# Maxima of two heads by one pair of 32-row products and one reduction, in the second attention of a four-stage kernel

## What was changed

The maxima come from the high halves alone, straight from where the rotated q and k are kept. A product now takes 32 rows, which hold two heads of 16 channels; a copy of q with the other head of each two set to zero (two copies, made by ScalarE with a scale of 0 or 1 for each partition) picks the head. Two such products, of heads e and e + 2 of the group, go to different rows of the array and to two banks, and one VectorE instruction reduces both banks. The banks of maxima fall from three to two, those of scores grow from three to four. The high halves and the copies of q are held twice, by the parity of the batch; the wait for the stacked halves goes from the first product of maxima of a batch to its first product of scores.

```diff
--- before.py
+++ after.py
@@ -790,7 +790,7 @@
     GROUPS = 2 * B
     AT_VALUES, AT_OUT = 3, 29
     AT_TRANSPOSE, AT_ROWS = 2, 4
-    BANKS = 3
+    BANKS = 4
     AT_TILES = {12: 0, 15: 1, 18: 2, 21: 3}
     with ExitStack() as ctx:
         sb = lambda n, s, t: ctx.enter_context(nc.sbuf_tensor("a1_" + n, s, t))
@@ -799,18 +799,19 @@
         w_h, w_l = sb("w_h", [P, 5, P], F16), sb("w_l", [P, 5, P], F16)
         w_raw = sb("w_raw", [P, 5, P], F32)
         wo = sb("wo", [P, 2, P], F32)
-        vecs = sb("vecs", [P, 5], F32)
+        vecs = sb("vecs", [P, 7], F32)
         bv = sb("bv", [P, P], F32)
         cos, sin = sb("cos", [P, D], F32), sb("sin", [P, D], F32)
         ident32 = sb("ident32", [P, P], F32)
         rot_a, rot_b = sb("rot_a", [P, 2, D], F32), sb("rot_b", [P, 2, D], F32)
-        qk_h, qk_l = sb("qk_h", [P, 2, D], F16), sb("qk_l", [P, 2, D], F16)
+        qk_h, qk_l = sb("qk_h", [P, 2, 2, D], F16), sb("qk_l", [P, 2, D], F16)
+        q_own = sb("q_own", [P, 2, 2, D], F16)
         q_st, k_st = sb("q_st", [P, RING, H, D], F16), sb("k_st", [P, RING, H, D], F16)
         values = sb("values", [P, 2, KD, H, M], F32)
         ctx_in, xn = sb("ctx_in", [P, D], F32), sb("xn", [P, D], F32)
         xh, xl = sb("xh", [P, D], F16), sb("xl", [P, D], F16)
         ch, cl = sb("ch", [P, D], F16), sb("cl", [P, D], F16)
-        negmax = sb("negmax", [P, 2, KD * HG], F32)
+        negmax = sb("negmax", [P, 2, HG, KD], F32)
         max_rows = sb("max_rows", [KD * HG, 2, P], F16)
         probs = sb("probs", [P, 3, HG, D], F32)
         plain = sb("plain", [P, 2, D], F32)
@@ -820,7 +821,7 @@
         halves_d = nc.dram_tensor("a1_dram_halves", (2, 4, P, D), F16, kind="Internal").ap()
         sums_d = nc.dram_tensor("a1_dram_sums", (2, HG, D), F32, kind="Internal").ap()
         inverse_d = nc.dram_tensor("a1_dram_inverse", (2, HG, D), F32, kind="Internal").ap()
-        ps_max, ps_st = ps("ps_max", [P, BANKS, D]), ps("ps_st", [P, BANKS, D])
+        ps_max, ps_st = ps("ps_max", [P, 2, D]), ps("ps_st", [P, BANKS, D])
         ps_o, ps_misc = ps("ps_o", [P, D]), ps("ps_misc", [P, D])
         ps_rows = ps_misc[0:KD * HG, 0:P]
         (ctx_loaded, bias_set, normed, in_high, inputs_split, projected, rot_step, rotated, evac_high, lows, ring_set, ones_set,
@@ -839,7 +840,7 @@
             nc, semaphores, "a1_", [(d[n], w_raw[:, k, :], w_h[:, k, :], w_l[:, k, :]) for k, n in enumerate(NAMES)],
             [(ident32[:, :], d["ident"]), (wo[:, :, :], d["wo1T"].rearrange("(k p) n -> p k n", p=P)), (cos[:, :], d["cos"]), (sin[:, :], d["sin"]),
              (bv[:, :], d["bv1"].to_broadcast([P, P]))]
-            + [(vecs[:, n:n + 1], d[name]) for n, name in enumerate(["bq1", "bq1p", "bk1", "bk1p", "bo1"])],
+            + [(vecs[:, n:n + 1], d[name]) for n, name in enumerate(["bq1", "bq1p", "bk1", "bk1p", "bo1"])] + [(vecs[:, 5:7], d["parity"])],
             first_context,
             [(words(k_st[:, 0:2, :, :]), 0, 0), (values[:, :, :, :, DH1:M].rearrange("p a k h n -> p (a k h) n"), WS, 0), (inverse[:, :, :], 0.0, 0)],
             [(words(q_st[:, 0:2, :, :]), 0, 0), (words(k_st[MR:MR + 1, 0:2, :, :]), 0x54005400, 1)], stats, mv, rstd[:, :, 0])
@@ -857,7 +858,7 @@
             def spill(n, m):
                 need(sp, lows, 2 * n + m + 1)
                 need(sp, stacked[m], 48 * (n - 1))
-                sp.dma_start(halves_d[n % 2, 2 * m, :, :], qk_h[:, m, :]).then_inc(spilled[m], 16)
+                sp.dma_start(halves_d[n % 2, 2 * m, :, :], qk_h[:, n % 2, m, :]).then_inc(spilled[m], 16)
                 sp.dma_start(halves_d[n % 2, 2 * m + 1, :, :], qk_l[:, m, :]).then_inc(spilled[m], 16)
 
             def stack(n, m):
@@ -946,7 +947,7 @@
             def rotated_lows(n, m):
                 need(pool, evac_high, 2 * n + m + 1)
                 need(pool, spilled[m], 32 * n)
-                pool.tensor_tensor(qk_l[:, m, :], rot_a[:, m, :], qk_h[:, m, :], ALU.subtract).then_inc(lows, 1)
+                pool.tensor_tensor(qk_l[:, m, :], rot_a[:, m, :], qk_h[:, n % 2, m, :], ALU.subtract).then_inc(lows, 1)
 
             def normalise(g):
                 pool.wait_ge(inverse_in, 16 * HG * (g + 1))
@@ -989,34 +990,40 @@
                                               True, True)
                 last.then_inc(projected, 1)
 
-            def max_product(i):
-                n, g, t, hh = i // STEPS, i // 16, i % 16 // HG, i % HG
+            def max_products(i):
+
+                n, g, t, e = i // STEPS, i // 16, i % 16 // HG, i % HG // 2
                 if i % STEPS == 0:
-                    for m in range(2):
-                        pe.wait_ge(stacked[m], 48 * (n + 1))
-                need(pe, maxed, i - BANKS + 1)
-                h = HG * (g % 2) + hh
-                nc.tensor.matmul(ps_max[:, i % BANKS, :], q_st[0:MR, n % RING, h, P * t:P * t + P], k_st[0:MR, n % RING, h, :],
-                                 start=True, stop=True).then_inc(max_scores, 1)
+                    pe.wait_ge(evac_high, 2 * n + 2)
+                need(pe, maxed, i // 2)
+                for c in range(2):
+                    at = DH1 * HG * (g % 2) + M * c
+                    rows = slice(at, at + M)
+                    last = nc.tensor.matmul(ps_max[:, c, :], q_own[rows, n % 2, e, P * t:P * t + P], qk_h[rows, n % 2, 1, :], start=True, stop=True)
+                last.then_inc(max_scores, 1)
 
             def transpose_maxima(g):
                 n = (g - 1) // 2
-                pe.wait_ge(maxed, 16 * g + 16)
+                pe.wait_ge(maxed, 8 * g + 8)
                 need(pe, maxrow, g)
                 if g % 2 == 1:
                     need(pe, v_sum, min(B, n + 2))
                     need(pe, residual, n - 1)
                 elif g > 0:
                     need(pe, rot_step, 4 * min(B, n + 3))
-                nc.tensor.transpose(ps_rows, negmax[:, g % 2, :], ident32[:, :]).then_inc(tposed, 1)
+                nc.tensor.transpose(ps_rows, negmax[:, g % 2, :, :].rearrange("p h t -> p (h t)"), ident32[:, :]).then_inc(tposed, 1)
 
             def max_step(i):
-                max_product(i)
+                if i % 2 == 0:
+                    max_products(i)
                 if i % 16 == AT_TRANSPOSE and i > 16:
                     transpose_maxima(i // 16 - 1)
 
             def score_product(s):
                 n, g, j, hh = s // STEPS, s // 16, s % 16 // HG, s % HG
+                if s % STEPS == 0:
+                    for m in range(2):
+                        pe.wait_ge(stacked[m], 48 * (n + 1))
                 if s % 16 == 0:
                     pe.wait_ge(rows_in, 16 * (g + 1))
                 if s == 2 * STEPS:
@@ -1091,12 +1098,19 @@
 
             def rotated_high(n, m):
                 need(act, rotated, 2 * n + m + 1)
-                need(act, spilled[m], 32 * n)
-                act.activation(qk_h[:, m, :], rot_a[:, m, :], ACT.Copy).then_inc(evac_high, 1)
+                need(act, spilled[m], 32 * (n - 1))
+                need(act, max_scores, STEPS // 2 * (n - 1))
+                if m == 0:
+                    for e in range(2):
+                        act.activation(q_own[:, n % 2, e, :], rot_a[:, 0, :], ACT.Copy, scale=vecs[:, 5 + e:6 + e])
+                act.activation(qk_h[:, n % 2, m, :], rot_a[:, m, :], ACT.Copy).then_inc(evac_high, 1)
 
             def place_maxima(g):
                 n, heads = g // 2, slice(HG * (g % 2), HG * (g % 2) + HG)
                 act.wait_ge(maxrow, g + 1)
+                need(act, scores, STEPS * (n - RING + 1))
+                if g == 4:
+                    act.wait_ge(ring_set, 1)
                 act.dma_start(q_st[MR:MR + 1, n % RING, heads, :], max_rows[:, g % 2, :]).then_inc(rows_in, 16)
 
             def exponential(s):
@@ -1150,12 +1164,11 @@
                                   bv[:, :].rearrange("p (h d) -> p h d", h=H).unsqueeze(1).to_broadcast([P, KD, H, DH1]), ALU.add).then_inc(v_sum, 1)
 
             def maxima(i):
-                g = i // 16
-                dve.wait_ge(max_scores, i + 1)
+                g, t, e = i // 16, i % 16 // HG, i % HG // 2
+                dve.wait_ge(max_scores, i // 2 + 1)
                 if i % 16 == 0:
                     need(dve, tposed, g - 1)
-                at = KD * (i % HG) + i % 16 // HG
-                dve.tensor_reduce(negmax[:, g % 2, at:at + 1], ps_max[:, i % BANKS, :], AX.X, ALU.max, negate=True).then_inc(maxed, 1)
+                dve.tensor_reduce(negmax[:, g % 2, e:e + 3:2, t], ps_max[:, :, :], AX.X, ALU.max, negate=True).then_inc(maxed, 1)
 
             def keep_rows(g):
                 dve.wait_ge(tposed, g + 1)
@@ -1165,7 +1178,8 @@
             def max_step(i):
                 if i % 16 == AT_ROWS and i > 16:
                     keep_rows(i // 16 - 1)
-                maxima(i)
+                if i % 2 == 0:
+                    maxima(i)
 
             def invert(g):
                 dve.wait_ge(compact_in, 16 * (g + 1))
@@ -2729,6 +2743,7 @@
```

(1 more changed line is left out.)

## What the kernel has to compute

```python
q = split_heads(_proj(x, Wq, bq))          # 8 heads x 512 positions x 16 channels
k = split_heads(_proj(c, Wk, bk))
v = split_heads(_proj(c, Wv, bv))
q = _apply_rotary(q_emb, q)
k = _apply_rotary(k_emb, k)
scores = jnp.einsum('bhtc,bhsc->bhts', q, k) / math.sqrt(K_CH)
p_attn = jax.nn.softmax(scores, axis=-1)
out = jnp.einsum('bhts,bhsc->bhtc', p_attn, v)
out = out.transpose(0, 1, 3, 2).reshape(b, N_HEADS * K_CH, t_t)
return _proj(out, Wo, bo)
```

## Baseline

| | us |
|---|---|
| median of 3 runs | 2341.35 |
| range of the runs | 2341.17 to 2341.49 |
| the profiled execution, its own time | 2344.23 |
| the profiled execution, its span | 2342.4 |
| TensorE busy over the span | 2002.7 |
| VectorE busy over the span | 1519.6 |
| ScalarE busy over the span | 1272.8 |
| GpSimd busy over the span | 1344.5 |
| first and last start of a product of maxima of the second attention | 1270.3 and 1775.2 |

### One profiled run, no edit

How to read it: one execution, slowest core, us unless ns; L and a number is a source line. 1 busy time by engine, 2 the same in 40 slices (tenths; PEclk the granted TensorE clock), 3 DMA queues, 4 the chain that set the end, 5 groups by cost and what they waited for, 6 DMA issues and landing times. The chain is left out here.

```text
span 2342.4 us, 35447 instructions
## 1 busy us (share of the span) xinstructions
PE 2002.7 (85%) x12000; PEld 776.3 (33%) x12000; DVE 1519.6 (65%) x2412; ACT 1272.8 (54%) x1901; POOL 1344.5 (57%) x887
## 2 busy tenths in 40 slices
PE   3999999999999966999884898998996539999970
PEld 1222222222222222444441222232321535666640
DVE  5555555555555557676556777877873876777758
ACT  2576666687777554554421665666665424545520
POOL 2687878887888754666704222232321657888850
PEclk8999999999999988999995999999998559999985
DMA  3122222122222047000003133322330236777738
GB/s 104 33 66 74 68 69 65 43 69 74 64 69 60 20 120 204 1 1 1 1 1 78 38 61 63 65 49 57 61 60 13 74 95 192 218 231 219 231 129 344
DMA packets 164968, 204.19 MB, mean 87 GB/s; under 512 B 40892, under 2 KB 112956, under 8 KB 162632
## 3 DMA queue, kind: packets, MB, share of 16 engines
q1 hardware_dynamic: 143832, 163.27, 25.0%
q0 software_dynamic: 15360, 33.60, 4.6%
q10 hardware_dynamic: 5616, 5.32, 0.7%
HBM read 158.75 MB, written 59.85 MB: 93 GB/s over the span
## 5 line engine op out<-in xcount | busy, mean ns | idle before, releaser
L700 DVE TENSOR_REDUCE a_negmax<-a_ps_max 128x2 f32<-128x1024 f32 x256 | 312.1, 1219 | 213.4 <-PE a_ps_max L477 213.4
L1158 DVE TENSOR_REDUCE a_negmax<-a_ps_max 128x1 f32<-128x512 f32 x512 | 328.3, 680 | 104.6 <-PE a_ps_max L999 104.0
L1105 ACT ACTIVATE a_probs<-a_ps_st 128x512 f32<-128x512 f32 x512 | 276.4, 597 | 166.5 <-PE a_ps_st L1026 166.3
L618 ACT ACTIVATE a_probs<-a_ps_st 128x1024 f32<-128x1024 f32 x256 | 262.4, 1025 | 163.9 <-PE a_ps_st L497 163.9
L430 POOL TENSOR_TENSOR a_added_up<-a_added_up,a_probs 128x1024 f32<-128x1024 f32 x128 | 301.7, 2357 | 10.1 <-ACT a_probs L618 7.8
L508 PE MATMUL a_ps_o<-a_probs,a_values 128*64 128x512 f32 x1024 | 276.2, 618 | 0.0
L430 POOL TENSOR_TENSOR a_added_up<-a_probs 128x1024 f32<-128x1024 f32 x64 | 150.5, 2352 | 152.6 <-ACT a_probs L618 152.5
L999 PE MATMUL a_ps_max<-a_k_st,a_q_st 96*128 96x512 f16 x512 | 204.2, 400 | 32.2 <-issue 27.2
L1026 PE MATMUL a_ps_st<-a_q_st,a_k_st 97*128 97x512 f16 x512 | 198.1, 391 | 1.4 <-ACT a_probs L1105 1.3
L43 PE MATMUL s_gu<-s_xT,m_gu_h 128*128 128x384 f16 x768 | 188.5, 328 | 1.9 <-DVE s_xT L2352 1.9
L954 POOL TENSOR_TENSOR a_heads_out<-a_plain,a_inverse 128x512 f32<-128x512 f32 x32 | 40.8, 1275 | 252.3 <-DMA a_inverse<-a_dram_inverse 252.3
(11 more groups left out here) (451 smaller groups left out, 4378.7 us busy)
## 6 DMA issues: line engine op xcount, KB each, us to landing
m_raw<-in_guT SPq DMA_DIRECT2D x32, 768.0 KB, 4.8
m_y_tok<-f_nothing SPq DMA_DIRECT2D x16, 1024.0 KB, 10.1
c_yg<-m_y_tok SPq DMA_DIRECT2D x16, 1024.0 KB, 8.0
a_inverse<-a_dram_inverse SPq DMA_DIRECT2D x124, 128.0 KB, 3.0
a_ctx_in<-in_ctx SPq DMA_DIRECT2D x32, 256.0 KB, 3.2
a_w_raw<-in_wgT SPq DMA_DIRECT2D x32, 256.0 KB, 3.0
a_w_raw<-in_wuT SPq DMA_DIRECT2D x32, 256.0 KB, 3.1
a_w_raw<-in_wdT SPq DMA_DIRECT2D x32, 256.0 KB, 2.8
```

What stands on the lines that cost most here:

```text
L618: act.activation(probs[:, s % RING, :, :], ps_st[:, :, :], ACT.Exp).then_inc(exped, 1)
L700: dve.tensor_reduce(negmax[:, v % 2, :, i % KD], ps_max[:, :, :], AX.X, ALU.max, negate=True).then_inc(maxed, 1)
L1105: act.activation(probs[:, s // HG % 3, s % HG, :], ps_st[:, s % BANKS, :], ACT.Exp, scale=DH1 ** -0.5).then_inc(exped, 1)
L1158: dve.tensor_reduce(negmax[:, g % 2, at:at + 1], ps_max[:, i % BANKS, :], AX.X, ALU.max, negate=True).then_inc(maxed, 1)
```

## Measured

Run time went up by 3.6%.

| | median, us | runs | ratio to before (95% interval) |
|---|---|---|---|
| before | 2341.42 | 4, 2341.17 to 2345.44 | |
| with the change | 2426.49 | 4, 2417.54 to 2437.72 | 1.0362 (1.0314 to 1.0409) |

What follows compares the result with a forecast made beforehand. TensorE's order of work was taken to bind, at 32.8 us a batch; a 27.5 us loop plus 3 to 4 gave about 31, saving about 27 us over 16 batches, the start cancelling: 2315 us, 8 in 10 between 2288 and 2345.

Steps and rivals of the forecast that it cites:

- The loop of pair, reduction and next pair takes 1.72 us: Second attention, maxima banks: 0.42 us to the reduction's start, 1.23 reducing, 0.07 handing back; 27.5 us a batch.
- What comes on top of the 27.5 us of 16 such loops is 3 to 4 us a batch: VectorE's other instructions and TensorE's long pieces, after overlap, add 3 to 4 us, making a batch about 31 us.
- The strongest way to the other side: Loop without overlap with VectorE's other work or TensorE's long pieces: a batch takes 33.5 us, the kernel ends at 2353.
- 256 pairs in place of 512 products take 54 us off TensorE: Maxima products on TensorE: a pair takes one product's pitch, 0.21 us, as in the first attention; about 54 us less.
- VectorE gains 16 us: Maxima reductions on VectorE: 512 at 0.64 us become 256 at 1.22 us, 16 us gained.
- A fourth bank of scores eases the wait for exponentials: Score banks: a fourth eases TensorE's waits on ScalarE, 59.4 us in the 440 us stretch; no saving stated.
- ScalarE has room for two more copies: ScalarE takes one more copy of about 0.6 us a batch, twice over for q, and has room.
- The start costs as much as it gains: Before the first score, 13 pairs cost some 3 us more than 26 products, about what starting without stacked halves gives back.

## Review

### Why the prediction was wrong

The forecast was 2315 us, faster by 26, and the kernel took 2426.49 us, slower by 85. The main cause is the arrangement of the banks of maxima: two banks filled together, reduced by one VectorE instruction, and filled again only then, in place of a ring of three with a reduction for each. Put back alone in the changed kernel, the ring of three (with three banks of scores) gave 2353.07 us, 73 us less; put alone into the kernel before (with the fourth bank of scores), the new arrangement gave 2417.32 us, 77 us more. How much of it is the missing third bank and how much the joint reduction is not told apart. The second cause is where ScalarE makes the two masked copies of q: with them moved from one block of three copies to single places two steps apart, the kernel took 2383.94 us, 42 us less. The two overlap, and with both undone it took 2325.99 us, against 2337.38 us for the kernel before on the same chip.

- *The loop of pair, reduction and next pair takes 1.72 us.* Right: 1.71 us in the trace at the full clock.
- *What comes on top of the 27.5 us of 16 such loops is 3 to 4 us a batch.* This is the step that failed most. A batch of the changed kernel at the full clock takes 35.5 us, 8 us on top. Eight intervals of a batch are 1.71 us, with TensorE idle for 0.79 us in five of them and 4.2 us in all eight, and the other eight sum to 21.8 us, from 1.96 to 4.4 us. I weighed TensorE's long pieces as an average, but with one pair in flight each interval costs the larger of the two engines' times, and idle time in a short one pays for nothing in a long one. The strongest way to the other side had been named, this loop with no overlap, but priced at 33.5 us a batch and 2353 us, short by 2 us a batch at the full clock.
- *256 pairs in place of 512 products take 54 us off TensorE.* Wrong: they take off about nothing. The distance of 0.21 us was read where pair followed pair of the same height, in the first attention. Here a pair stands between full-height products, 0.32 us after one and 0.32 us before the next, where those follow each other at 0.22 us. Two heads cost 0.86 us in place of 0.88. With the banks and the copies out of the way the kernel won 11 us, not 54, and these have their likeliest source elsewhere: the kernel before stood 27.2 of 440 us waiting for the stacked halves, a wait that is gone.
- *VectorE gains 16 us.* The price was right, 1224 ns for the double reduction, but VectorE's idle time before its reductions rose from 104.6 to 199.6 us: it was not short of time.
- *A fourth bank of scores eases the wait for exponentials.* It did not: 61.4 us of that wait in 440 us against 59.4 before, and with three banks of scores in place of four the kernel with the copies apart took 2387.23 us against 2383.94, ratios to before whose intervals overlap.
- *ScalarE has room for two more copies.* In its sum, yes: it is busy 263 of 440 us. But three copies in a row held back exponentials by so much that TensorE stood 1.70 us, 1.2 us a batch in all. The rest of the 42 us came with TensorE's granted clock, which the prediction left out: 0.92 between 1330 and 1760 us with the copies in one block, 1.00 with them apart.
- *The start costs as much as it gains.* It cost 7.9 us: the first exponential came at 1294.5 us in place of 1286.6. With the ring of three it came at 1285.0.

On the clock, what the runs show is this. In the changed kernel the granted clock falls to 0.50, 1.2 of 2.4 GHz, in stretches such as 1399.6 to 1409.8 us. Each fall of the steady stretch begins within 7 us of the end of a wait of TensorE of 1.7 to 2.8 us for late exponentials, in batches in which it waits for reductions too; five of fourteen such waits have no fall. Waits for reductions alone don't bring it down: the new banks in the kernel before kept 0.99. Nor do the 32-row products: with the copies apart it is 1.00. Nor does the block of copies alone: with it and the ring of three it is 0.98. Copies in one block with two pairs of banks of maxima and only two banks of scores gave 0.88. The falls cost the changed kernel some 32 us by an estimate from its batches, 37.8 us on average between 1331.9 and 1747.7 us against 35.5 at the full clock, over 14 batches. The kernel before has falls of its own, some 8 us by the same working (32.6 us on average, 32.1 at the full clock), so about 25 of the 85 us go with the clock; what exactly tips it stays open.

### What to carry to other kernels

Before a ring of small buffers is made one large one, write down the intervals one by one: with a single buffer in flight each costs the larger of what its producer and its consumer need, and the sum of these is the time, whatever the engines' averages say. Read the price of an instruction next to the same neighbours that it will have; a product of another height between full ones costs two changes. Put added work of an engine that has room into single places between the work that others wait for, and look at the granted clock as well as at the waits.

### What the hardware showed that I had not expected

Going from a full-height product to a 32-row one took 0.32 us from start to start and coming back 0.32, at 0.22 us between products of one height. The two 32-row products of a pair start 3 ns apart. The Trainium skill, in "TensorE: Matmul & The Clock Gate", section "The mechanism", has matmuls on different row groups overlap with starts about 4 ns apart; the trace agrees.

With one pair of banks of maxima, moving ScalarE's two masked copies by two and four steps took the granted clock over 430 us from 0.92 to 1.00. With the ring of three and the copies in one block it was 0.98 over 440 us.
